# A graph layer's main pass with every turn written out instead of a loop over pairs of turns

## The diff under test

`one_pass` gets a flag. In the main pass each engine's program now holds turns 0 to 32 one after another, with the turn's number a constant, so that there is no loop, no branch back and no register behind the waits and offsets. The further passes, which run only for edges that did not fit, keep the loop. What is computed, and the order of the work on each engine, are as before.

```diff
-        def one_pass(eng, head, turn, drain):
+        def one_pass(eng, head, turn, drain, written_out):
             head()
+            if written_out:
+                for n in range(TURNS + 1):
+                    turn(n, n // 2, n % 2)
+                drain()
+                return
             turn(0, 0, 0)
             turn(1, 0, 1)
             with eng.Fori(1, TURNS // 2 - 1) as half:
...
-                one_pass(sp, head, turn, lambda: None)
+                one_pass(sp, head, turn, lambda: None, main)
...
-                one_pass(act, head, turn, drain)
+                one_pass(act, head, turn, drain, main)
...
-                one_pass(pool, lambda: None, turn, lambda: None)
+                one_pass(pool, lambda: None, turn, lambda: None, main)
...
-                one_pass(dve, head, turn, end)
+                one_pass(dve, head, turn, end, main)
...
-                one_pass(pe, head, turn, end)
+                one_pass(pe, head, turn, end, main)
```

## The computation

```python
def reference(x, src, dst, edge_attr_32, edge_weight, L0_gnn_W, L0_gnn_b):
    # x (6250, 128); src, dst (206250,), sorted by dst; edge_attr_32 (206250, 32); edge_weight (206250,)
    h = jnp.maximum(_layernorm(x, axis=-1), 0.0)
    msg_x = edge_weight[:, None] * h[dst]
    agg = jax.ops.segment_sum(msg_x, src, num_segments=6250)
    msg_e = edge_weight[:, None] * edge_attr_32
    agg_e = jax.ops.segment_sum(msg_e, src, num_segments=6250)
    return x + jnp.concatenate([agg, agg_e], axis=1) @ L0_gnn_W + L0_gnn_b
```

## The kernel as it stood

| what | value |
|---|---|
| time, median of 3 runs | 2182.36 us (2181.84 to 2183.59) |
| the profiled execution: time, span | 2179.4 us, 2177.6 us |
| PE matmul busy | 1771.1 us (81%), 14437 instructions |
| DVE busy | 1766.9 us (81%), 4539 instructions |
| ACT busy | 1102.8 us (51%), 2581 instructions |
| POOL busy | 1676.5 us (77%), 997 instructions |
| of POOL: the indirect DMAs of L651 | 1655.5 us busy, 972 of them, mean 1703 ns; idle before them 419.7 us |
| instruction fetch, queues q8 and q14 | 2.56 MB and 1.45 MB |
| chain that ended last | PE 66%, DVE 18%, "issue" 9% |

### One profiled run, no edit

One profiled execution on the slowest core, in us unless ns is written; L12 is line 12 of the kernel. 1 busy time (PEld: TensorE's weight loads), 2 busy tenths in 40 slices (PEclk: granted clock), 3 DMA queues, 4 the chain that ended last, 5 costly groups with the idle time before them and its releaser, 6 DMA issues.

```text
span 2177.6 us, 50643 instructions
## 1 busy us (share of the span) xinstructions
PE 1771.1 (81%) x14437; PEld 1578.5 (72%) x14437; DVE 1766.9 (81%) x4539; ACT 1102.8 (51%) x2581; POOL 1676.5 (77%) x997
## 2 busy tenths in 40 slices
PE   2588888898888889888888888888888888889870
PEld 2477777787777778777777877777787777777860
DVE  5589888888787888879788887878788787888844
ACT  3365545555554555545454554545455454555520
POOL 3188888888887887878788787878878787888850
PEclk8799999999999999999999999999999999999975
DMA  8655555555555555555555555545545555555426
GB/s 240 192 94 90 81 82 88 78 82 89 82 84 81 83 79 83 81 79 90 79 79 85 77 81 79 90 78 80 85 76 86 80 83 79 89 74 84 54 25 238
DMA packets 302323, 198.01 MB, mean 91 GB/s; under 512 B 111012, under 2 KB 268981, under 8 KB 301480
## 3 DMA queue, kind: packets, MB, share of 16 engines
q0 software_dynamic: 139968, 63.11, 32.0%
q1 hardware_dynamic: 160396, 126.30, 21.0%
q10 hardware_dynamic: 1626, 4.59, 0.7%
HBM read 114.20 MB, written 80.31 MB: 89 GB/s over the span
## 4 chain that ended last, share of the span: by engine, by line
PE 66%; DVE 18%; issue 9%; DMA 1%; ACT 1%; SPq 1%; DVEq 1%
PE Mr_ps L1052 18%; PE Or_ps L1062 16%; PE R_ps L1029 10%; DVE area_x L824 9%; PE Ms_ps L994 9%; PE Ys_ps L1004 9%; PE TC_ps L1043 4%; DVE xb_sb L832 3%; DVE OH L810 1%; DVE xb_sb L955 1%; DVE rank L796 1%; PE TC_ps L1018 1%; DVE area_g L752 1%; DMA area_g<-table 1%; PE TC_ps L1016 1%
## 5 line engine op out<-in xcount | busy, mean ns | idle before, releaser
L651 POOL DMA_INDIRECT table<-area_g,index x972 | 1655.5, 1703 | 419.7 <-issue 231.4
L1052 PE MATMUL Mr_ps<-area_x 125*128 125x128 f32 x3136 | 471.2, 289 | 212.0 <-DVE area_x L824 207.3
L1052 PEld LDWEIGHTS Mr_ps<-area_x 125*128 125x128 f32 x3136 | 391.7, 193 | 308.2 <-DVE area_x L824 294.1
L832 DVE TENSOR_TENSOR xb_sb<-xb_sb,Or_ps 128x384 f32<-128x384 f32 (+1 forms) x480 | 281.8, 587 | 244.2 <-PE Or_ps L1062 243.9
L1062 PE MATMUL Or_ps<-G_r,area_x 128*128 128x128 f32 x3136 | 455.8, 285 | 9.6 <-DVE xb_sb L832 9.6
L824 DVE SCALAR_TENSOR_TENSOR area_x<-ramp,area_x 125x128 f32<-125x128 f32 x1568 | 451.5, 345 | 0.0
L1029 PE MATMUL R_ps<-OH,pay 128*101 128x512 bf16 (+1 forms) x1920 | 446.6, 342 | 3.2 <-DVE OH L810 2.4
L543 ACT COPY area_x<-Mr_ps 128x384 f32<-128x384 f32 (+1 forms) x480 | 243.4, 507 | 390.5 <-PE Mr_ps L1052 356.3
L1062 PEld LDWEIGHTS Or_ps<-G_r,area_x 128*128 128x128 f32 x3136 | 402.2, 197 | 11.2 <-issue 10.5
L810 DVE TENSOR_SCALAR OH<-wide,pos,valid 128x1226 bf16<-128x1226 f16 x640 | 386.5, 605 | 0.1
L994 PE MATMUL Ms_ps<-area_g,X_s 128*97 128x128 f32 x1944 | 282.3, 282 | 68.3 <-issue 63.5
(11 more groups left out here) (114 smaller groups left out, 1015.6 us busy)
## 6 DMA issues: line engine op xcount, KB each, us to landing
src_bc<-src_by_chunk_rows SPq DMA_DIRECT2D x162, 384.0 KB
ea_s<-in_edge_attr_dram SPq DMA_DIRECT2D x162, 96.0 KB
table<-area_g,index POOLq DMA_INDIRECT x972
ea_r<-in_edge_attr_dram SPq DMA_DIRECT2D x32, 320.0 KB
table<-zeros SPq DMA_DIRECT2D x3, 3136.0 KB, 15.3
G_s<-g_rows SPq DMA_DIRECT2D x162, 32.0 KB, 3.4
area_h<-table SPq DMA_DIRECT2D x7, 448.0 KB, 7.0
area_x<-table SPq DMA_DIRECT2D x7, 448.0 KB, 10.8
```

What stands on the lines that cost most here:

```text
L651: pool.indirect_dma_start(tables[r], bass.IndirectOffsetOnAxis(index[:, s, k:k + 1], 0), rows[:, s, k, 0:F], None, bounds_check=bound, oob ...
L832: dve.tensor_tensor(xb_sb[:, h0:h0 + k, :], xb_sb[:, h0:h0 + k, :], Or_ps[:, 0:k * P].rearrange("p (k c) -> p k c", c=P), ALU.add).then_in ...
L1052: last = pe.matmul(Mr_ps[:, i * P:(i + 1) * P], XT[0:SLOTS, (par + s) % 2, h0 + i - HIS[s], 0:P], LW[0:SLOTS, (par + 1 + j) % 2, i, :], st ...
```

## Measured

Faster: a run takes 4.1% less time than it did.

The written-out kernel takes 2095.05 us (median of 4 runs, 2086.99 to 2096.76) against 2182.1 us before: a ratio of 0.9594, with a 95% interval of 0.9568 to 0.9620. The profiled execution's span fell by 85.0 us, from 2177.6 to 2092.6 us.

The account below looks back on a forecast made before the run. The prediction took nearly full POOL to limit the gain: of PE's 78 us about 60 us could come through, 50 were counted, so 2182 - 50 = 2132 us, with a range of 2117 to 2160.

Parts of the forecast that it names:

- PE's side: At the loop's thirteen back edges, PE's stops and slow matmuls go; PE alone would gain about 13 x 6 = 78 us.
- straight code runs without stops: In the written-out main pass, code can run without stops, as turns 30 to 32 show.
- The fetching: Instruction queues: stays about as it is, since they already bring 4 MB for 50643 executed instructions.
- the forecast's sum for a slower kernel: Straight code over 28 turns outruns its fetch: fifteen more stops at 4.6 us, about 2251 us; chance of slower 0.06.
- POOL as a ceiling: POOL, nearly full, lets about 60 us of PE's 78 through; 50 counted, since POOL and PE now and then hold each other up.
- gaps of 0.30 us: Idle time in front of each of POOL's 972 indirect DMAs, expected to stay: 291.6 us.
- The idle time of POOL that could go: Before POOL's indirect DMAs: 419.7 us less 291.6 and the first wait of 67.9 leaves about 60 us.
- The scatters' busy time: POOL's 972 indirect DMAs take 1655.5 us; the forecast gave no reduction of this.
- The end of POOL's work: At the kernel's end, the ending was said to move forward with the pass.

## Looking back

### Why the direction was right and the size too small

**The main cause.** The 13 back edges of the loop, the jumps from the end of its body to its start, cost about 77 us of the main pass, 5.9 us each. At each, PE stops twice, 4.9 us in all, beside fetches of instructions, DVE stops once for 2.2 to 2.6 us, and PE then runs its matmuls at half the clock. With the loop cut to six back edges and the register work kept, the kernel took 2138.5 us, 40 us less than before; with no back edge, and no register work either, it takes 2095.05 us.

**What a back edge looks like.** At one back edge of the kernel before, PE stopped from 1060.33 to 1063.07 us and, two matmuls later, from 1063.81 to 1065.88 us. DVE stopped for 2.22 us there; POOL's scatters went on, with gaps of at most 1.3 us at any of the 13. The trace has the fetches beside the stops. PE's instructions come by queue q8: with PE alone written out q8 moves 2.00 MB, as with everything written out, and with all but PE written out it moves 2.56 MB, as before. At this back edge two blocks of 16,384 bytes were under way on q8 from 1059.94 to 1061.24 us and from 1063.36 to 1064.53 us; PE went on at 1063.07 and at 1065.88 us, 1.8 and 1.35 us after each had ended. All 13 back edges have two such blocks at the same places. That PE waited for them is read from these times; no run tried it by itself. The Trainium skill ("Runtime: NRT & Kernel Launch", section "Instruction fetch mechanics") says that a taken branch to a page outside the two that are held forces a fetch before execution goes on. The first stop and its fetch agree with it.

During the stop the granted clock falls. The windows of the kernel before: ahead of a back edge, just behind it, and after that (us, then busy time of each engine with its instructions, then PEclk, DMA share, GB/s):

```profile
1050.00:1060.00 10.00, 9.00 (x77) 8.03 (x76) 9.21 (x24) 5.84 (x14) 8.48 (x6) 1.00 0.56 90
1062.30:1072.30 10.00, 7.16 (x35) 6.59 (x36) 4.74 (x15) 1.42 (x3) 8.48 (x6) 0.50 0.63 94
1074.00:1084.00 10.00, 8.87 (x78) 8.08 (x77) 7.60 (x20) 5.79 (x15) 5.76 (x4) 1.00 0.29 27
```

In the second row PEclk is 0.50, the 1.2 GHz level, and PE, busy for 7.16 us, gets through 35 matmuls where the rows around it have 77 and 78 in 9.00 and 8.87 us. Written out, one window over the pass has the clock at full:

```profile
200.00:1900.00 1700.00, 1502.76 (x12678) 1336.60 (x12676) 1510.30 (x3868) 936.24 (x2217) 1431.88 (x851) 1.00 0.56 85
```

PE's busy time fell by 34.7 us over 13 back edges, 2.7 us each, for the same matmuls. With 63.5 / 13 = 4.9 us of idle time this makes 7.6 us on PE. The turn gains less, since the written-out PE waits longer for DVE a little later. Matched one by one in the two traces, in the mean of the 13, the 37 matmuls from the last one ahead of the stop took 12.2 us and take 4.5 us; the next 44 took 6.9 us and take 8.7 us. Together that is 6.0 us for each back edge.

**The sum, by turns.** The loop's 28 turns took 1760.1 us and take 1673.3 us. A turn inside a loop but without a back edge takes 60.1 us (most such turns, in a loop of seven iterations of four turns), an undisturbed written-out one 59.4 us. So 1760.1 - 28 x 60.1 = 77.3 us were the back edges, 28 x 0.7 = 19.6 us the register work, and 1673.3 - 28 x 59.4 = 10.1 us is what POOL now holds back: 77.3 + 19.6 - 10.1 = 86.8 us. (Here the 77.3 also hold what the turns between back edges took above 60.1 us: they took 60.6 us in the mean, and turns with a back edge 65.5 us.)

**Right: PE's side.** The forecast read 6 us for each back edge off the chain of waits, 78 us in all; 77 us were measured. That straight code runs without stops was right too. The fetching, which was to stay about as it was, fell from 4.01 to 2.94 MB. In the forecast's sum for a slower kernel a stop was put at 4.6 us; PE's idle time at the back edges, 63.5 us for 13, makes it 4.9 us, and that kernel 2255 us instead of 2251 us.

**Left out: the register work.** The forecast had no term for it, and it cost about 20 us. Waits whose counts come from a register make DVE start the adds to `xb_sb` 0.09 us late, seven times a turn, which is nearly all of the 0.7 us by which a loop turn without a back edge is longer (60.0 against 59.3 us with half of POOL's scatters left out). With everything but PE written out the kernel took 20 us less than before although PE's stops were all there. The first loop turn took 59.5 us then, so PE's own register work costs nothing visible.

**Wrong: POOL as a ceiling.** The step that failed is the one that let only 60 us, then 50, of PE's 78 come through, because POOL's 972 scatters and their gaps of 0.30 us seemed to leave no more. With half of the scatters left out in both kernels the change was worth 92.5 us; with all of them, 87 us. So POOL takes back about 5 us, less than the spread of the runs (about 10 us), and not the 28 us between 78 and 50: its scatters cost the written-out kernel 12.7 us, but the loop had paid 7 us for them too. The idle time of POOL that could go was judged fairly: of the 60 us, 45.8 went. What failed is that this was taken for all that POOL could give, in two places:

- The scatters' busy time was taken as fixed. It fell from 1655.5 to 1633.3 us, from 1703 to 1680 ns each. It was 1701 ns with a loop body of four turns, and 1949 ns with half of the scatters left out. The shortest is 1546 or 1547 ns in every kernel, so the mean is not fixed by the work alone.
- The end of POOL's work was taken to move the end of the kernel one for one. Before, POOL's last scatter began 26.4 us ahead of the first load of the sums; after, 8.9 us ahead.

The timelines of POOL and of the DMA queue at the end, before:

```profile
2104.01 1.55 POOL L651 DMA_INDIRECT table<-area_g,index  x1 [0.30 <-issue]
2130.46 3.20 SPq L456 DMA_DIRECT2D area_h<-table  x7
```

and after:

```profile
2036.10 1.55 POOL L656 DMA_INDIRECT table<-area_g,index  x1 [0.30 <-issue]
2044.95 4.88 SPq L461 DMA_DIRECT2D area_h<-table  x7
```

Before, POOL was done at 2105.6 us and PE had 18.9 us of its last turn, which took 64 us, still to do; POOL had been keeping up with a slower PE. After, PE is ahead, POOL's backlog in the row buffers is worked off beside PE's last turn, and the two end within 0.5 us of each other, at 2037.6 and 2038.1 us. POOL's idle time before its scatters, without the first wait, fell from 351.8 to 306.0 us (45.8 us), its busy time by 22.2 us, and the lag at the end by 17.6 us: 85.6 us, against 85.0 us of the span.

The waits of ACT for the row buffers grew from 1.9 to 331.2 us, and yet only five of 28 turns were longer by 1 us or more: ACT, busy for 52% of the span, had time to spare, and five buffers take up the rest.

**Open.** What stretches a scatter from 1546 ns was not tried by itself, and why the mean fell with the loop gone was not isolated. In the trace of the kernel before, the 107 scatters of over 1.9 us lie beside DVE's two-operand operations on SBUF for 0.89 us in the mean and the 528 of under 1.6 us for 0.41 us, but 16 of the long ones lie beside hardly any (under 0.05 us), so this does not settle it. How the 5.9 us divide between the stop and the lower clock was not tried either.

### What to carry to other kernels

A loop's back edge can stop several engines at once (here PE and DVE): look for "issue" in front of the first instruction of the body, once for each iteration, and for a lower PEclk behind it. If the stops coincide, removing one engine's gives only part: here 40 us with PE alone written out, and 85 us with all. The other engines alone gave 20 us, but of register work and not of stops; whether a gain lies in the turns with a back edge or in all turns tells the two apart. Fewer, longer iterations give their share without writing all out (40 us with seven of the thirteen back edges gone). An engine that is busy back to back is a ceiling only if its instruction times are fixed and its end sets the end of the kernel; check both before a gain is cut down to its idle time.

### What the runs showed of the hardware that was not expected

- A loop of a single iteration leaves no register work: 44352 instructions against 50643 with the loop over pairs of turns, at 2094.6 us.
- Each of PE's two stops at a back edge, of 2.74 and 2.07 us at the one shown, has one fetched block of 16,384 bytes beside it; DVE has one stop of 2.2 to 2.6 us, and POOL's gaps there are at most 1.3 us.
- A wait on two counts from a register delayed DVE by 0.09 us behind the matmuls it waited for.
- The indirect DMA of 128 rows on POOL took from 1546 to 2588 ns, with means from 1680 to 1949 ns among these kernels, and never less than 0.30 us between two of them.
